# A four-layer transformer kernel on one core: scale and shift on ScalarE, adds by sequence, and constant products ahead of the turns

**Trace summary.** How to read it: one execution, slowest core, us unless ns; L and a number is a source line. 1 busy time by engine, 2 the same in 40 slices (tenths; PEclk the granted TensorE clock), 3 DMA queues, 4 the chain that set the end, 5 groups by cost and what they waited for, 6 DMA issues and landing times. The chain is left out here.

```text
span 3690.7 us, 62537 instructions
## 1 busy us (share of the span) xinstructions
PE 2824.2 (77%) x23570; PEld 2088.4 (57%) x23570; DVE 1962.0 (53%) x6578; ACT 1444.3 (39%) x3218; POOL 635.9 (17%) x853
## 2 busy tenths in 40 slices
PE   5888867766776887978878878878878878869363
PEld 2344656544564755756756746647647647648252
DVE  2566333466434356656656656656666566544311
ACT  1343333333564644434433424334334334337210
POOL 1122021233211011111111111111121111100303
PEclk7787989977898989989989989989989989979676
DMA  6201535400554500000000000000000000014353
GB/s 237 105 23 50 170 109 182 128 26 24 171 164 133 182 11 7 2 8 7 3 8 7 3 10 5 5 10 3 5 12 3 9 4 3 4 58 127 88 149 100
DMA packets 146506, 216.99 MB, mean 59 GB/s; under 512 B 20376, under 2 KB 99232, under 8 KB 146080
## 3 DMA queue, kind: packets, MB, share of 16 engines
q1 hardware_dynamic: 133920, 187.80, 16.7%
q0 software_dynamic: 12288, 25.19, 2.3%
HBM read 159.83 MB, written 53.08 MB: 58 GB/s over the span
## 5 line engine op out<-in xcount | busy, mean ns | idle before, releaser
L1108 ACT ACTIVATE ex<-bank 128x512 f32<-128x512 f32 x896 | 483.7, 601 | 648.5 <-PE bank L440 452.2
L1553 DVE TENSOR_REDUCE mx<-bank 128x4 bf16<-128x512 f32 x640 | 408.2, 683 | 135.1 <-PE bank L419 75.2
L926 POOL TENSOR_TENSOR rstd<-vare,power 128x2 f32<-128x2 f32 x192 | 135.8, 707 | 1519.6 <-DVE vare L1359 1519.6
L523 PE MATMUL bank<-qm,expert 128*128 128x128 f32 x1872 | 275.1, 295 | 2.1 <-ACT ex L1108 1.4
L992 POOL TENSOR_TENSOR oT<-oT 128x128 f32<-128x128 f32 x256 | 118.8, 464 | 874.2 <-DVE oT L1667 874.2
L595 PE MATMUL bank<-ev,ex 128*128 128x65 f32 x2048 | 267.9, 274 | 0.0
L368 PE MATMUL bank<-hT,wproj 128*128 128x256 f32 x736 | 258.1, 451 | 12.7 <-ACT hT L1072 12.4
L595 PEld LDWEIGHTS bank<-ev,ex 128*128 128x128 f32 x2048 | 259.8, 194 | 8.0 <-DVE mx L1553 1.8
L935 POOL DMA_INDIRECT sent<-tail_tok,pos x192 | 191.5, 997 | 412.8 <-DVE pos L1481 369.2
L358 PE MATMUL bank<-ident,h_tok 128*128 128x128 f32 x224 | 64.3, 382 | 253.2 <-DVE h_tok L1365 131.0
L523 PEld LDWEIGHTS bank<-qm,expert 128*128 128x128 f32 x1872 | 253.9, 210 | 6.1 <-issue 5.7
(11 more groups left out here) (201 smaller groups left out, 5195.2 us busy)
## 6 DMA issues: line engine op xcount, KB each, us to landing
expert<-in_moe SPq DMA_DIRECT2D x78, 578.0 KB, 4.0
expert<-in_moe SPq DMA_DIRECT2D x78, 512.0 KB, 3.8
expert<-in_moe SPq DMA_DIRECT2D x78, 384.0 KB, 3.2
sent<-zeros SPq DMA_DIRECT2D x8, 2560.0 KB, 9.6
qm<-sent SPq DMA_DIRECT2D x234, 64.0 KB, 3.4
answered<-qm SPq DMA_DIRECT2D x234, 64.0 KB
ctxT<-ctx_kept SPq DMA_DIRECT2D x32, 128.0 KB, 2.0
wproj<-in_wproj SPq DMA_DIRECT2D x1, 3328.0 KB
```

The costliest lines, as they stand in the source:

```text
L523: mm = nc.tensor.matmul(ps[:, chunk(c)], expert[s][:, t % SLOTS, chunk(c)], t_turned[s][:, t % 2, :], start=True, stop=True)
L1108: give(nc.scalar.activation(ex[s][:, i], ps[:].rearrange("p (i q) -> p i q", i=4), ACT.Exp, scale=SCALE), *key)
L1553: give(nc.vector.tensor_reduce(mx[s][:, b, HB * i:HB * i + HB], ps[:].rearrange("p (i k) -> p i k", i=HB), AX.X, ALU.max), *k, "s", b, i)
```

**Timings so far.**

- runs: 3690.53, 3695.73, 3698.24 us
- profiled execution, its own time: 3692.59 us
- its span, first to last instruction: 3690.7 us
- mean granted clock of TensorE: 0.872
- TensorE busy: 2824.2 us (77%), 23570 matmuls
- TensorE weight loads: 2088.4 us (57%)
- VectorE busy: 1962.0 us (53%)
- ScalarE busy: 1444.3 us (39%)
- GpSimd busy: 635.9 us (17%)

**Computes.**

```
x1 = norm(self_attention(n) + n) * g1 + be1        # n = norm(x)
x2 = norm(x1 + cross_attention(x1, ctx)) * g2 + be2
x3 = norm(x2 + relu(x2 @ Wf1 + bf1) @ Wf2 + bf2) * g3 + be3
x  = x + x3
```

**Modification.** TensorE: `turn_normed` opens its bank first, multiplies `identb` by the constant `masks` (128x512, bf16) into it `idle` times, 4 for L0, L1 and L2a, 10 for L2b and F, 6 for E, 8 for L3, and then waits for `ln_ready` and transposes over it. Scale and shift of L2b and F are columns in ScalarE's copy to `hT`; VectorE normalizes `hh` in place and makes the scaled and shifted `h` afterwards (`gained`). The residual add and its statistics are made by sequence, the first right after the first division (`done`). y and out are made, signalled, added and measured by sequence, in a bank each. be3 is added to x in F, ahead of y. The yields and their costs stay as they are, so the order of the steps does too.

```diff
+    + [f"f1{c}" for c in range(CH)] + ["g1", "be1", "g2", "be2"] + ...     # COLS
# TensorE
-                def turn_normed(k):
+                def turn_normed(k, idle, src=h_tok[s]):
+                    ps = open_bank("g", *k, "hT")
+                    for n in range(idle):
+                        nc.tensor.matmul(ps[:], identb[:, 0, :], masks[:], start=True, stop=True)
                     pe.wait_ge(sem[f"ln_ready{s}"], w.next(f"ln_ready{s}"))
-                    turn(k, h_tok[s], "hT")
+                    for b in range(NB):
+                        mm = nc.tensor.transpose(ps[:, seq(b)], src[:, b, :], ident[:])
+                    filled(mm, *k, "hT")
-                    ps = open_bank("g", *k, "out")
                     for b in range(NB):
-                        nc.tensor.matmul(ps[:, seq(b)], wtsT[s][:, seq(b)], ebias[:], start=True, stop=False)
+                        ps = open_bank("g", *k, "out", b)[:, 0:P]
+                        nc.tensor.matmul(ps, wtsT[s][:, seq(b)], ebias[:], start=True, stop=False)
                         for p in range(HP):
-                            mm = nc.tensor.matmul(ps[:, seq(b)], mixedT[s][:, p, seq(b)], W(f"Eo{p}"), ...
-                    filled(mm, *k, "out")
+                            mm = nc.tensor.matmul(ps, mixedT[s][:, p, seq(b)], W(f"Eo{p}"), ...
+                        filled(mm, *k, "out", b)
-                    turn_normed(k)
+                    turn_normed(k, 4)                 # L0, L1, L2a
+                    turn_normed(k, 10, hh_tok[s])     # L2b, F
+                    turn_normed(k, 6)                 # E
+                    turn_normed(k, 8)                 # L3
-                    ps = open_bank("s2", *k, "y")
                     for b in range(NB):
+                        ps = open_bank("s2", *k, "y", b)
                         for c in range(CH):
...
-                    filled(mm, *k, "y")
+                        filled(mm, *k, "y", b)
# ScalarE
+                def gained(k, n):
+                    give(nc.scalar.activation(hT[s][:], take(*k, "hT")[:, 0:NT], ACT.Identity, bias=col(f"be{n}"),
+                                              scale=col(f"g{n}")), *k, "hT")
-                    evacuate(hT[s][:], *k, "hT")
+                    gained(k, "1")                    # L2b; in F gained(k, "2")
# VectorE
+                def stat(src, b):
+                    return nc.vector.bn_stats(stats[s][:, b, :], src[:, b, :])
+                def turned_plain(src):
+                    normed(src, src).then_inc(sem[f"ln_ready{s}"], 1)
+                    dve.wait_ge(sem[f"ln_ready{s}"], w.next(f"ln_ready{s}"))
+                def gained(src, gain, shift):
+                    settle(nc.vector.tensor_tensor(h[:], src[:], row(gain), ALU.mult))
+                    settle(nc.vector.tensor_tensor(h[:], h[:], row(shift), ALU.add))
+                def residual(b):
+                    settle(nc.vector.tensor_tensor(hh[:, b, :], h[:, b, :], att_tok[s][:, b, :], ALU.add))
+                    return stat(hh, b)
                     divide(0)
+                    if done is not None:
+                        done(0)
-                    ps = take(*k, "out")
-                    settle_given(nc.vector.tensor_tensor(x[:], x[:], b2(ps[:, 0:NT]), ALU.add), *k, "out")
-                    norm(x)
+                    for b in range(NB):
+                        ps = take(*k, "out", b)
+                        settle_given(nc.vector.tensor_tensor(x[:, b, :], x[:, b, :], ps[:, 0:P], ALU.add), *k, "out", b)
+                        ins = stat(x, b)
+                    norm_of_stats(ins)
-                    yield from attend(k, tail)
-                    settle(nc.vector.tensor_tensor(hh[:], h[:], att_tok[s][:], ALU.add))
-                    norm(hh)
+                    yield from attend(k, tail, done=residual)      # L2a; L2b alike
+                    norm_of_stats(residual(1))
-                    turned(hh, gain=row("g1"), shift=row("be1"))
+                    turned_plain(hh)
                     taken(*k, "k")
                     split_keys()
                     yield "turn"
                     w.next(f"queries_ready{s}")
+                    gained(hh, "g1", "be1")
                     yield "q"
...
-                    turned(hh, gain=row("g2"), shift=row("be2"))
+                    turned_plain(hh)
                     yield "turn"
+                    gained(hh, "g2", "be2")
+                    taken(*k, "hT")
+                    nc.vector.tensor_tensor(x[:], x[:], row("be3"), ALU.add)
                     settle(nc.vector.tensor_tensor(hh[:], h[:], row("bf2"), ALU.add))
                     yield "ffn"
...                                                   # y added by sequence, as out above
-                    settle(normed(hh, h, gain=row("g3"), shift=row("be3")))
+                    settle(normed(hh, h))
+                    settle(nc.vector.tensor_tensor(h[:], h[:], row("g3"), ALU.mult))
                     settle(nc.vector.tensor_tensor(x[:], x[:], h[:], ALU.add))
```

More of the change, by code:

```diff
@@ L103 @@
 COLS = ["L0q", "L0k", "L1q", "L1k", "L3q", "L3qs", "L3k", "L3ks"] + [f"E{m}{p}" for p in range(HP) for m in "qk"] \
-    + [f"f1{c}" for c in range(CH)] + [f"{n}{i}" for n in ("L0q", "L1q") for i in range(HB)]
+    + [f"f1{c}" for c in range(CH)] + ["g1", "be1", "g2", "be2"] + [f"{n}{i}" for n in ("L0q", "L1q") for i in range(HB)]
 ROWS = ["L0v", "L0o", "L1v", "L1o", "L2v1", "L2v2", "L3v", "L3o", "g1", "be1", "g2", "be2", "g3", "be3",
@@ L648, in gated_attention @@
                     taken(*k, f"mixedT{HP - 1}")
-                    ps = open_bank("g", *k, "out")
                     for b in range(NB):
-                        nc.tensor.matmul(ps[:, seq(b)], wtsT[s][:, seq(b)], ebias[:], start=True, stop=False)
+                        ps = open_bank("g", *k, "out", b)[:, 0:P]
+                        nc.tensor.matmul(ps, wtsT[s][:, seq(b)], ebias[:], start=True, stop=False)
                         for p in range(HP):
-                            mm = nc.tensor.matmul(ps[:, seq(b)], mixedT[s][:, p, seq(b)], W(f"Eo{p}"), start=False,
+                            mm = nc.tensor.matmul(ps, mixedT[s][:, p, seq(b)], W(f"Eo{p}"), start=False,
                                                   stop=p == HP - 1)
-                    filled(mm, *k, "out")
+                        filled(mm, *k, "out", b)
                     yield "out", 3.9, 3.0
@@ L685, in stream @@
                         tail_turn(tail)
-                    turn_normed(k)
+                    turn_normed(k, 4)
                     yield "turns", 0.5, 0.6
@@ L709, in stream @@
                     yield "kv", 0.9, 2.5
-                    turn_normed(k)
+                    turn_normed(k, 10, hh_tok[s])
                     yield "turn", 0.25, 0.6
@@ L731, in stream @@
                         taken(*k, "h", c)
-                    ps = open_bank("s2", *k, "y")
                     for b in range(NB):
+                        ps = open_bank("s2", *k, "y", b)
                         for c in range(CH):
-                            mm = nc.tensor.matmul(ps[:, seq(b)], hid[s][:, 0, c, seq(b)], wf["wf2"][:, chunk(c)],
+                            mm = nc.tensor.matmul(ps[:, 0:P], hid[s][:, 0, c, seq(b)], wf["wf2"][:, chunk(c)],
                                                   start=c == 0, stop=c == CH - 1)
-                    filled(mm, *k, "y")
+                        filled(mm, *k, "y", b)
                     yield "ffn", 1.8, 4.0
@@ L741, in stream @@
                     k = (s, i, "E")
-                    turn_normed(k)
+                    turn_normed(k, 6)
                     yield "turn", 0.25, 0.6
@@ L749, in stream @@
                     yield "kv", 1.3, 1.0
-                    turn_normed(k)
+                    turn_normed(k, 8)
                     yield "turn", 0.25, 0.6
@@ L1277, in stream @@
                     k = (s, i, "F")
-                    evacuate(hT[s][:], *k, "hT")
+                    gained(k, "2")
                     yield "turn"
@@ L1349, in rows_of, with norm_of_stats @@
                     return x_tok[s][:, NB * i:NB * (i + 1), :]
+                def stat(src, b):
+                    return nc.vector.bn_stats(stats[s][:, b, :], src[:, b, :])
                 def norm(src, which=0):
                     for b in range(NB):
-                        ins = nc.vector.bn_stats(stats[s][:, b, :], src[:, b, :])
+                        ins = stat(src, b)
+                    norm_of_stats(ins, which)
+                def norm_of_stats(ins, which=0):
                     settle(ins)
@@ L1540, in come, with attend @@
                     norm(rows_of(i))
-                def attend(k, tail=None, coming=None, rot=False):
+                def attend(k, tail=None, coming=None, rot=False, done=None):
                     def divide(b):
@@ L1776, in stream @@
                     w.next(f"queries_ready{s}")
+                    gained(hh, "g1", "be1")
```

(23 more changed lines are left out.)

**Forecast.** TensorE's queue, its work and its waits for VectorE, was taken as the bound. Shorter chains less late products (-32 us), clock (-75) and first two phases (+12) gave -95 us: 3600, range 3545 to 3680.

**Outcome.** Change in run time: -2.7%.

The changed kernel takes 3586.3 us (median of 8 runs, 3578.3 to 3603.4) against 3688.4 for the kernel before on the same chip (8 runs): a ratio of 0.9729, 95% interval 0.9705 to 0.9752, 100 us or 2.7% faster. Its profiled execution takes 3597.5 us, span 3595.4. The prediction was 3600, range 3545 to 3680.

A forecast was written before the change was run, and what follows sets the result against it.

The forecast's parts named there:

- What bounds: Third phase: TensorE's queue sets the end, busy 83%; 27.8 us of waits a round before the h_tok transposes.
- Gain and shift: L2b and F turns: moving both operations to ScalarE saves 3.6 us a round, less 0.4 for the longer copy.
- Halves: Add and statistics by sequence: 1.4 us a round saved at the residual, 0.7 more at y and out.
- be3's 0.9: Chain from y to the E turn: one VectorE operation leaves it, saving 0.9 us a round.
- Late products: Third-phase turns: constant products unfinished when h_tok is ready cost 1.9 us a round, at F, E and L2a.
- The clock: Third phase: filled waits keep TensorE at full clock, 10 us a round, 75 us in all.
- First two phases: L0 and L1 turns: late products charged 12 us; a clock gain of 0 to 15 us not counted.
- The factor of 7.5 rounds: Third phase: eight rounds counted as 7.5, because the first half round has smaller waits.
- (1) little clock: Third phase: clock hardly changes, stretches at half clock move but stay; 3650 to 3676 us, chance 0.22.
- (2) products at half clock: Ahead of each turn: products keep landing at half clock and come late; slower, 3765 us, chance 0.09.
- (3) more clock everywhere: Clock also rises in the first two phases and two remaining half-clock stretches go; 3545 to 3560 us, chance 0.08.

The follow-up runs named there:

- The chains alone: Changed kernel with no constant products at any turn, all else as changed: 0.9919 of the kernel before, 30 us faster than it.
- the doubled kernel: Changed kernel with twice the constant products in the third phase (8, 20, 20, 12, 16 for L2a, L2b, F, E, L3): 0.9953 of the kernel before.
- numbers by stream: Changed kernel with third-phase constant products set per stream to the waits its trace shows, L0 and L1 at 4: 0.9710 of the kernel before.

**Why the prediction was right, and where its terms were off.**

- What bounds: TensorE's order with the waits for VectorE ahead of the turns. Right; they fell from 27.8 to 5.7 a round ("about 7") and the round to 252.7 (253).
- Gain and shift, 3.6 less 0.4: right in kind. The runs show about 4 us a round for the move at the changed kernel, but by another sum: 1.8 us of waits at two turns, nearly nothing at F of stream 0, and 3.0 us of clock, which the term of 3.6 did not have. The copy was mis-sized: its growth is 0.18, not 0.10, 0.7 a round. The cause is a reading error: 1.93 for four is a merged row of instructions that overlap; one of them takes 0.57. The Trainium skill's page "ScalarE: Activation LUTs" (What ACT_TABLE_LOAD costs) has about 93 ns for each pointer operand, two here, and the 564 ns of the trace against 384 for the plain copy agree with it.
- Halves, 1.4 and 0.7: the step itself is 0.33 as computed, but the round gives back at most 1.1 of 2.1. The step that failed is that the 0.35 goes "four times": at F of stream 0 the normalization (1976.10) stands right behind work for the other stream (L1700, at 1975.76), at L2b of stream 0 behind the other's gates, and at L2b of stream 1 (1875.86) behind the other's L1584 (until 1875.94), so an earlier statistic gains nothing there. Only F of stream 1 has the normalization waiting for its own rstd (0.81 at 1905.42).
- The chains alone came out short by 1.5 us (4.7 a round instead of 6.2). The copy's 0.3 and the halves' 1.0 would be most of it; the halves' part is no larger than what two traces differ by. be3's 0.9 has no run of its own.
- Late products, 1.9 a round: F and L2a of stream 0 show 0.65 and 0.56, E nothing, 1.2 together in the round shown, and the price of a late product was right (the doubled kernel). That the number had to fill the wait was wrong: half of it does as well.
- The clock, 10 a round: TensorE's work at half clock fell by 25.8 us, worth 12.9. Products on top of the shorter chains gain 262.2 - 252.7 = 9.5 net of what is late, where 8.1 was forecast, and 2 of the 9.5 come only with both parts.
- First two phases, +12: failed. The run with them alone shows +4 (-3 to +11), and left out of the changed kernel they make no difference that can be told. The charge for lateness was made and the clock's return there left at 0 "not counted", although it was bounded at 15.
- So the third phase was expected to give 107 and gave 94 to 100 (the run without products in L0 and L1, and the two traces), and the first phases were overcharged by some 8 to 18: the total is right partly by luck, because the two errors have opposite signs. The factor of 7.5 rounds has a part in it: by the traces it is 7.0.
- Rivals: (1) little clock, refuted by 0.97 and by the 70 us of the products. (2) products at half clock: the L1 turn above shows some, but in the round shown of the third phase all run at full clock. (3) more clock everywhere: the first phases did rise to 0.87, without a gain that can be seen.

What stays open: what the halves are worth, and be3 by itself; why half the products lose 3.3 us of clock a round and no time; and why the higher clock of the first two phases gives nothing that can be seen.

**What to carry over.**

Where a queue is the bound and its clock falls beside its waits, the waits cost twice: once themselves, and once in the work behind them at half speed; read the granted clock beside the waits, not only busy shares. Work without use put into such a wait is worth it while it ends before the wait does; past that point each piece costs its own length on the path, so choose rather too few: half as many gave the same time and double threw away 83 of the 100 us. Operations that scale and shift what is copied anyway can go into the copy, here 0.18 us there against 0.91 in the chain; price them by the duration of one instruction, never by a merged row divided by its count.

**What the runs showed of the hardware.**

- 128x512 bf16 products that nobody reads, in one bank that is then overwritten, keep the granted clock up: 0.92 without them, 0.96 with them alone, in the same window.
- Ten of them in a row take 2.32 us at full clock, 0.216 each.
- ScalarE, 128x256 f32 from a bank: 384 ns as a plain copy, 468 with a bias column, 564 with scale and bias columns.
- A higher clock need not bring time: with numbers by stream it is 0.98 instead of 0.97 and the round stays at 252.6; in L0 and L1 it rose from 0.82 and 0.84 to 0.90 and 0.88 (four products alone), and the time was 4 us more (3 less to 11 more).
